# A graph network's edge scores: one running line per partition becomes four strands, batches of 8 become 16, the key ring goes from two to three

### What does this kernel compute?

```python
q = (x @ Wq_w + Wq_b)[dst]
k_base = k_node[src] + k_rel[edge_type] + Wk_b
score_base = jnp.sum(q * k_base, axis=-1)
scores = (score_base[:, None] + q @ v_rule.T) * scale
...
proj = jnp.einsum('nd,rdo->nro', x, W_r)
msg = proj[src, edge_type] * attn_mean[:, None]
```

### What does the change do?

Each partition's 784 columns are cut into four strands of 196 columns. A step of the running query row now takes four columns at once, one of each strand, so there are 196 steps of 128 x 656 floats, each as a product and a sum (two instructions), in place of 784 steps of two halves of 128 x 82. A batch is 4 steps, so 16 columns; there are 48 such batches and two of 8. Four query rows per partition are gathered at the start instead of one. Keys lie in a ring of three buffers, the loaded rows and the query rows in rings of two. All 784 columns of indices are converted once, ahead of the gathers. GpSimd waits for `used` of the batch three back, the sync queue for the last step of the batch two back. The stage's loops over batches (VectorE, GpSimd, sync) are unrolled in the program. The work on TensorE and ScalarE stays.

```diff
--- before.py
+++ after.py
@@ -18,6 +18,7 @@
 EFULL = N_EDGES // NC
 EREST = N_EDGES - EFULL * NC
 U = 8
+KRING = 3
 STEPS = NC // (2 * U)
 PAD_NODE = NP - 1
 WIDE = 1024
@@ -2371,55 +2372,59 @@
     banks, wide = 8, TYPES * D // 8
     assert STEPS == NB - 1
     with Space(nc, name) as s:
-        krow = s.sb("krow", [P, 2, U, D])
-        zrow = s.sb("zrow", [P, 2, U, QROW])
-        qrow = s.sb("qrow", [P, 2, U, QROW])
-        prod = s.sb("prod", [P, U, D])
-        pick = s.sb("pick", [P, U, TYPES])
-        part = s.sb("part", [P, 2, U])
-        idx = s.sb("idx", [P, 2, U], I32)
-        first = s.sb("first", [P, 1], I32)
+        krow = s.sb("krow", [P, KRING, WIDTH, D])
+        zrow = s.sb("zrow", [P, 2, WIDTH, QROW])
+        qrow = s.sb("qrow", [P, 2, WIDTH, QROW])
+        begin, kept = s.sb("begin", [P, STRANDS, QROW]), s.sb("kept", [P, STRANDS, QROW])
+        prod = s.sb("prod", [P, WIDTH, D])
+        pick = s.sb("pick", [P, WIDTH, TYPES])
+        part = s.sb("part", [P, 2, WIDTH])
+        idx = s.sb("idx", [P, NC], I32)
+        first = s.sb("first", [P, STRANDS], I32)
         fed = s.sb("fed", [P, P])
         proj = s.sb("proj", [P, TYPES * D])
         bank = [s.ps(f"bank{k}", [P, wide]) for k in range(banks)]
-        vs, fi, fg = s.sem("vs"), s.sem("fi"), s.sem("fg")
+        vs, headed, begun, indexed = s.sem("vs"), s.sem("headed"), s.sem("begun"), s.sem("indexed")
+        stepped, used = s.sem("stepped"), s.sem("used")
         feed, multiplied, copied = s.sem("feed"), s.sem("multiplied"), s.sem("copied")
         stored = [s.sem(f"stored{h}") for h in range(2)]
-        idx_ready, got, zgot, used = ([s.sem(f"{n}{h}") for h in range(2)] for n in ("idx", "got", "zgot", "used"))
+        got, zgot = [s.sem(f"got{r}") for r in range(KRING)], [s.sem(f"zgot{h}") for h in range(2)]
+
+        def landed(k):
+            return 16 * STRANDS * sum(b - a for a, b in TURNS[k % KRING:k + 1:KRING])
+
         with s.block() as block:
             @block.vector
             def _(eng):
                 v = nc.vector
                 chain = Chain(eng, vs)
-                chain(v.tensor_copy(first[:], g.dst[:, 0:1]))
-                for h in range(2):
-                    v.tensor_copy(idx[:, h], g.src[:, U * h:U * h + U]).then_inc(idx_ready[h], 1)
-                v.tensor_copy(part[:, 0, 0:1], g.dst[:, 0:1]).then_inc(fi, 1)
-                eng.wait_ge(fg, 16)
-                for i in range(STEPS):
-                    chain.loop(i, 2 * (2 * U + 6))
-                    for h in range(2):
-                        c = bass.ds(i * 16 + 8 * h, U)
-                        hold(eng, zgot[h], i * 16 + 16)
-                        for u in range(U):
-                            for f in range(2):
-                                if u:
-                                    chain.until(1)
-                                w = slice(f * QROW // 2, (f + 1) * QROW // 2)
-                                prev = qrow[:, h, u - 1, w] if u else qrow[:, 1 - h, U - 1, w]
-                                chain.add(v.scalar_tensor_tensor(qrow[:, h, u, w], prev, order.keep[:, bass.ds(i * 16 + 8 * h + u, 1)],
-                                                                 zrow[:, h, u, w], ALU.mult, ALU.add))
-                        chain.until()
-                        hold(eng, got[h], i * (16 * U) + 16 * U)
-                        chain.add(v.tensor_tensor(prod[:], krow[:, h], qrow[:, h, :, 0:D], ALU.mult))
-                        chain.add(v.tensor_tensor(pick[:], bc_mid(g.iota[:, 0:TYPES], U), bc_last(g.type[:, c], TYPES), ALU.is_equal))
-                        chain(v.tensor_copy(qv[:, :, c].rearrange("p a j -> p j a"), qrow[:, h, :, D + TYPES:QROW]))
-                        chain.add(v.tensor_reduce(part[:, 0], prod[:], AX, ALU.add))
-                        chain(v.tensor_tensor(pick[:], pick[:], qrow[:, h, :, D:D + TYPES], ALU.mult))
-                        chain(v.tensor_reduce(part[:, 1], pick[:], AX, ALU.add))
-                        v.tensor_tensor(base[:, c], part[:, 0], part[:, 1], ALU.add).then_inc(used[h], 1)
-                        hold(eng, used[h], i + 1)
-                        v.tensor_copy(idx[:, h], g.src[:, bass.ds(i * 16 + 16 + 8 * h, U)]).then_inc(idx_ready[h], 1)
+                v.tensor_copy(first[:], strands(g.dst[:, 0:NC], 0, 1)[:, :, 0]).then_inc(headed, 1)
+                v.tensor_copy(idx[:], g.src[:, 0:NC]).then_inc(indexed, 1)
+                eng.wait_ge(begun, 16 * STRANDS)
+                last = begin[:]
+                for k, (lo, hi) in enumerate(TURNS):
+                    n, r, h = STRANDS * (hi - lo), k % KRING, k % 2
+                    eng.wait_ge(zgot[h], 16 * (k // 2 + 1))
+                    q, z = by_strand(qrow[:, h, 0:n]), by_strand(zrow[:, h, 0:n])
+                    for u in range(hi - lo):
+                        if lo + u:
+                            eng.wait_ge(stepped, lo + u)
+                        chain(v.tensor_tensor(kept[:], last, bc_last(by_step(order.keep[:])[:, lo + u], QROW), ALU.mult))
+                        v.tensor_tensor(q[:, :, u], kept[:], z[:, :, u], ALU.add).then_inc(stepped, 1)
+                        last = q[:, :, u]
+                    kind = strands(g.type[:], lo, hi)
+                    chain(v.tensor_tensor(by_strand(pick[:, 0:n]), g.iota[:, 0:TYPES].unsqueeze(1).unsqueeze(1).to_broadcast([P, STRANDS, hi - lo, TYPES]),
+                                          bc_last3(kind, TYPES), ALU.is_equal))
+                    eng.wait_ge(stepped, hi)
+                    chain.add(v.tensor_tensor(pick[:, 0:n], pick[:, 0:n], qrow[:, h, 0:n, D:D + TYPES], ALU.mult))
+                    chain.add(v.tensor_copy(qv.rearrange("p a (c j) -> p c j a", c=STRANDS)[:, :, lo:hi], q[:, :, :, D + TYPES:QROW]))
+                    eng.wait_ge(got[r], landed(k))
+                    chain(v.tensor_tensor(prod[:, 0:n], krow[:, r, 0:n], qrow[:, h, 0:n, 0:D], ALU.mult))
+                    chain.add(v.tensor_reduce(part[:, 1, 0:n], pick[:, 0:n], AX, ALU.add))
+                    chain(v.tensor_reduce(part[:, 0, 0:n], prod[:, 0:n], AX, ALU.add))
+                    v.tensor_tensor(strands(base, lo, hi), part[:, 0, 0:n].rearrange("p (c u) -> p c u", c=STRANDS),
+                                    part[:, 1, 0:n].rearrange("p (c u) -> p c u", c=STRANDS), ALU.add).then_inc(used, 1)
+                    eng.wait_ge(used, k + 1)
 
             @block.tensor
             def _(pe):
@@ -2463,24 +2468,28 @@
 
             @block.gpsimd
             def _(pool):
-                pool.wait_ge(fi, 1)
-                nc.gpsimd.indirect_dma_start(out=qrow[:, 1, U - 1, :], out_offset=None, in_=g.table_q,
-                                             in_offset=bass.IndirectOffsetOnAxis(ap=first[:, 0:1], axis=0)).then_inc(fg, 16)
-                for i in range(STEPS):
-                    for h in range(2):
-                        hold(pool, idx_ready[h], i + 1)
-                        for u in range(U):
-                            nc.gpsimd.indirect_dma_start(out=krow[:, h, u, :], out_offset=None, in_=g.table_k,
-                                                         in_offset=bass.IndirectOffsetOnAxis(ap=idx[:, h, u:u + 1], axis=0)).then_inc(got[h], 16)
+                pool.wait_ge(headed, 1)
+                for c in range(STRANDS):
+                    nc.gpsimd.indirect_dma_start(out=begin[:, c, :], out_offset=None, in_=g.table_q,
+                                                 in_offset=bass.IndirectOffsetOnAxis(ap=first[:, c:c + 1], axis=0)).then_inc(begun, 16)
+                pool.wait_ge(indexed, 1)
+                for k, (lo, hi) in enumerate(TURNS):
+                    if k >= KRING:
+                        hold(pool, used, k - KRING + 1)
+                    for u in range(hi - lo):
+                        for c in range(STRANDS):
+                            j = c * STRIDE + lo + u
+                            nc.gpsimd.indirect_dma_start(out=krow[:, k % KRING, c * (hi - lo) + u, :], out_offset=None, in_=g.table_k,
+                                                         in_offset=bass.IndirectOffsetOnAxis(ap=idx[:, j:j + 1], axis=0)).then_inc(got[k % KRING], 16)
 
             @block.sync
             def _(sp):
-                z = g.spread_q[0:EP, :].rearrange("(p j) w -> p (j w)", j=NC)
-                for i in range(STEPS):
-                    for h in range(2):
-                        hold(sp, idx_ready[h], i + 1)
-                        sp.dma_start(zrow[:, h].rearrange("p u w -> p (u w)"),
-                                     z[:, bass.ds(i * (2 * U * QROW) + h * U * QROW, U * QROW)]).then_inc(zgot[h], 16)
+                z = g.spread_q[0:EP, :].rearrange("(p c j) w -> p c (j w)", c=STRANDS, j=STRIDE)
+                for k, (lo, hi) in enumerate(TURNS):
+                    if k >= 2:
+                        sp.wait_ge(stepped, TURNS[k - 2][1])
```

(2 more changed lines are left out.)

### What does the profiler show before the change?

One profiled execution on the slowest core, in us unless ns is written; L12 is line 12 of the kernel. 1 busy time (PEld: TensorE's weight loads), 2 busy tenths in 40 slices (PEclk: granted clock), 3 DMA queues, 4 the chain that ended last, 5 costly groups with the idle time before them and its releaser, 6 DMA issues. The chain is left out here.

```text
span 8054.2 us, 28049 instructions
## 1 busy us (share of the span) xinstructions
PE 1049.1 (13%) x4502; PEld 696.7 (9%) x4502; DVE 4038.4 (50%) x8039; ACT 762.4 (9%) x1695; POOL 5141.0 (64%) x4956
## 2 busy tenths in 40 slices
PE   7500001700000000000025554000000001000000
PEld 5500001600000000000022221000000001000000
DVE  8974447844444333333335665668333334245255
ACT  1011112300000010000013332000000003000002
POOL 0067771067777757777755666667777766767764
PEclk9998555955555555555567887555555555555555
DMA  2080000024333323333325665332333321233232
GB/s 50 1 328 8 2 2 9 16 53 108 98 98 97 96 85 104 93 94 94 94 65 198 249 252 210 101 101 76 104 94 94 94 84 51 83 94 110 83 106 60
DMA packets 556796, 772.01 MB, mean 96 GB/s; under 512 B 122155, under 2 KB 433249, under 8 KB 537033
## 3 DMA queue, kind: packets, MB, share of 16 engines
q1 hardware_dynamic: 379284, 375.57, 14.6%
q0 software_dynamic: 159120, 283.64, 13.9%
q10 hardware_dynamic: 18210, 111.02, 3.6%
HBM read 357.68 MB, written 412.16 MB: 96 GB/s over the span
## 5 line engine op out<-in xcount | busy, mean ns | idle before, releaser
L2473 POOL DMA_INDIRECT l2s_krow<-table_k,l2s_idx x784 | 771.2, 984 | 433.8 <-issue 254.6
L927 POOL DMA_INDIRECT l2z_rows<-proj,l2z_idx x784 | 847.2, 1081 | 255.6 <-issue 243.7
L927 POOL DMA_INDIRECT l1z_rows<-table,l1z_idx x784 | 826.4, 1054 | 280.6 <-issue 246.6
L776 POOL DMA_INDIRECT l3z_rows<-table,l3z_idx x784 | 804.2, 1026 | 303.3 <-issue 237.4
L927 POOL DMA_INDIRECT l0z_rows<-table,l0z_idx x784 | 833.6, 1063 | 257.0 <-issue 246.6
L1916 POOL DMA_INDIRECT first_sj<-scores,first_atdst x544 | 558.7, 1027 | 182.5 <-issue 182.5
L2410 DVE SCALAR_TENSOR_TENSOR l2s_qrow<-l2s_qrow,g_dokeep,l2s_zrow 128x82 f32<-128x82 f32 x1568 | 369.3, 299 | 210.4 <-DVE l2s_qrow L2410 133.7
L2428 PE MATMUL l2s_bank<-l2o_wr,l2s_fed 128*128 128x512 f32 x800 | 409.3, 670 | 316.6 <-ACT l2s_fed L2452 203.2
L752 DVE SCALAR_TENSOR_TENSOR l3z_acc<-l3z_acc,l3z_xx,l3z_msg 128x128 f32<-128x128 f32 x784 | 277.9, 354 | 324.3 <-DVE l3z_acc L752 189.4
L960 DVE TENSOR_TENSOR l1z_msg<-l1z_rows,l1z_factors 128x1024 f32<-128x1024 f32 (+1 forms) x50 | 60.0, 1200 | 648.6 <-DMA l1z_rows<-table,l1z_idx 648.6
L960 DVE TENSOR_TENSOR l2z_msg<-l2z_rows,l2z_factors 128x1024 f32<-128x1024 f32 (+1 forms) x50 | 60.0, 1200 | 599.0 <-DMA l2z_rows<-proj,l2z_idx 598.6
(11 more groups left out here) (581 smaller groups left out, 5193.8 us busy)
## 6 DMA issues: line engine op xcount, KB each, us to landing
proj<-l2s_proj ACTq DMA_DIRECT2D x100, 1024.0 KB
spread_q<-prep_zero SPq DMA_DIRECT2D x98, 656.0 KB
l2s_zrow<-spread_q SPq DMA_DIRECT2D x98, 656.0 KB
prefix<-l0z_acc SPq DMA_DIRECT2D x196, 256.0 KB
prefix<-l1z_acc SPq DMA_DIRECT2D x196, 256.0 KB
prefix<-l2z_acc SPq DMA_DIRECT2D x196, 256.0 KB
prefix<-l3z_acc SPq DMA_DIRECT2D x48, 1040.0 KB
l0z_rows<-table,l0z_idx POOLq DMA_INDIRECT x784
```

The source lines that it names most:

```text
L776: nc.gpsimd.indirect_dma_start(out=rows[:, k % RING, u, :], out_offset=None, in_=table, in_offset=bass.IndirectOffsetOnAxis(ap=idx[:, lo + ...
L927: nc.gpsimd.indirect_dma_start(out=rows[:, k % RING, c * (hi - lo) + u, :], out_offset=None, in_=table, in_offset=bass.IndirectOffsetOnAxi ...
L2473: nc.gpsimd.indirect_dma_start(out=krow[:, h, u, :], out_offset=None, in_=g.table_k, in_offset=bass.IndirectOffsetOnAxis(ap=idx[:, h, u:u ...
```

### How long did it take before?

| | before |
|---|---|
| time, median of 3 runs | 8062.68 us (8051.15 to 8071.29) |
| time of the profiled execution | 8056.19 us |
| span of its profile | 8054.2 us |
| GpSimd (POOL) busy | 5141.0 us, 64% |
| VectorE (DVE) busy | 4038.4 us, 50% |
| TensorE (PE) busy | 1049.1 us, 13% |
| ScalarE (ACT) busy | 762.4 us, 9% |

### Did it help?

The edit saved 0.73% of the run time.

| | before | after |
|---|---|---|
| median of 10 runs | 8058.18 us (8032.11 to 8077.36) | 8001.5 us (7956.52 to 8032.11) |
| time of the profiled execution | 8056.19 us | 7973.05 us |
| span of its profile | 8054.2 us | 7971.3 us |

The ratio of after to before is 0.9927, with a 95% interval of 0.9907 to 0.9948: the kernel became faster by about 57 us. The forecast was 118 us and a range of 7890 to 7985 us; the time lies above it.

The account below looks back on a forecast made before the run. The prediction took the changed stage to be bound by the GpSimd-VectorE loop, then by GpSimd's gathers alone: about 1090 us in place of 1208, so 8062.7 - 118 = 7945 us, between 7890 and 7985, with 0.95 for faster.

Parts of the forecast that it names:

- the conversion of indices: Changed stage: GpSimd waited 179.2 us for VectorE to convert indices; taken out of the loop, this wait goes.
- The estimate of 0.85 us for a step's operation: Changed stage, VectorE: each 128x656 operation takes 0.85 us, between 696 and 1227 ns; 8 in a batch take 6.8 us.
- the new bound: Changed stage: VectorE needs some 16 us for 16 columns, under 20 us or more of gathers, so GpSimd becomes the bound.
- the shape of the sum: Changed stage: 784 gathers are 1083 us; with four first rows and tail about 1090 in place of 1208 us.
- 1071 ns and a gap of 311: Pace borrowed from the next stage's unrolled gathers, which never wait for VectorE: 1.38 us each, 1083 us for 784.
- the tail of 2 us: End of the changed stage: a slightly longer tail, 2 us, added to the gathers' 1083 us.
- the 1208 us: Length of the changed stage before the change, which about 1090 us was to replace, so 118 us go.
- the forecast's bad case: Doubled query-row loads compete with projection stores; at 45 us each, batches every 26 us, stage 1274 us, time 8129 us.
- dismissed in one sentence: Projections beside the changed stage: TensorE is idle before the stage ends, so they don't set its length.

### Why was the prediction right in direction and too large?

**What was right.** That GpSimd and VectorE held each other up through the conversion of indices, and that this wait would go. It went entirely: GpSimd's idle time in the stage fell from 433.8 to 238.9 us, what is left being the gap of 0.30 us behind each of 784 gathers. The estimate of 0.85 us for a step's operation (842 ns measured) and that VectorE wouldn't be the new bound (it waits 457 us for keys) held, and so did the shape of the sum, since nothing but the gathers' pace set the stage's length.

**The step that failed.** The forecast gave a gather 1071 ns and a gap of 311, the means of the next stage, since those gathers "never wait for VectorE". Measured are 1149 ns and a gap of 305, and with them the gathers run over 1138 us in place of 1083. These 55 us are nearly all of the miss (forecast 118 us, measured 57). The other 6 are small terms: the gathers started 8.9 us later than before, not 5; the tail of 2 us didn't come; and the 1208 us from which the forecast subtracts are 4 above the 1203.8 between the first and the last gather.

**The main cause.** A gather waits for VectorE without any semaphore: if it starts under a VectorE operation that has both operands in SBUF, it ends 0.82 us after that operation, however long it is (only gathers that started within 0.04 us of the operation's start escaped). The change made such operations longer: steps of 0.84 us in place of 0.30, a product of 2.29 us in place of 1.23. By pairing ends in the trace, 161 us of the gathers' time are such holds, 31 us before the change. This was then shown on the chip. With the product replaced by a reduction of the same length but one operand, the mean gather fell from 1149 to 1067 ns and the stage's gathers from 1138 to 1075 us, as was expected of this cause (to the microsecond by some luck, for a second bound lies close by). To see it in the kernel's time, the exchange between TensorE and ScalarE that computes the projections was cut down in two kernels, so that it couldn't set the end of the stage: with the changed VectorE program the kernel took 7993.4 us, with product and steps replaced by reductions 7947.1. The next stage, from which the figure of 1071 ns was taken, keeps its factors and the products that its running sums add up in PSUM, so its long operations have one SBUF operand each and don't hold gathers: in its first part 73 gathers started under one and took 0.953 us at most. Later ones take up to 1.94 us, but none of them ends 0.81 to 0.83 us behind the operation under which it starts; they belong to the slower pace told of below. That was the difference that the forecast didn't look at.

The Trainium skill, "SBUF — State Buffer", section "Who interferes with whom", says that a VectorE instruction with two SBUF inputs contends with a GpSimd instruction that reads SBUF, and that `tensor_reduce` never does. The trace agrees: 3.06 us under the product, 0.94 us under a reduction of 2.28 us. The same section also reports that `tensor_tensor` did not stall DMAs in a probe; for gathers, which take their indices from SBUF, the measurement here decides, and they are held. Whether it is the reading of the indices that is held, no run tests.

**What 1071 ns really are.** With holds taken away, in part or nearly all, the gathers didn't come down to 0.94 + 0.30 = 1.24 us but to 1.37 us each, in all four kernels in which product, steps or both were replaced (1074 to 1077 us for 784), also with the projections' exchange gone. This 1.37 is no steady pace. Where nothing holds them, gathers start 1.25 to 1.28 us apart at first, and later ones 1.40 to 1.41 us, in this stage as in the next; with product and steps replaced the change comes after some 175 gathers. With the steps left to hold them and only the product replaced, the gathers start 1.37 us apart up to about the 620th, and 1.40 us only from there. In each of these kernels the gathers got 23 or 24 us ahead of a pace of 1.40 us before they fell to it, and 784 x 1.40 less 23 is 1075 us: so taking away one kind of hold or both gave the same. In the changed kernel the holds keep them at 1.45 us, above this bound. The forecast's pace, then, was near the least that the gathers allow, and its stage was never to be had with holds on top. What sets the 1.40 us wasn't found. It isn't straight-line code, as the prediction's word "unrolled" suggests: the loops of the kernel before are loops of Python, so its program has an instruction for each gather already, and what the description of the change says of unrolling is no difference between the two.

**What the parts are worth.** With one running line and the old steps, but the ring of three, batches of 16 and the indices converted once, the kernel took 8016.1 us (ratio 0.9954, 0.9930 to 0.9979). The whole change has 0.9927 (0.9907 to 0.9948). By these ratios about six tenths of the gain are from rings, batches and indices; the intervals overlap, so a gain of the strands by themselves isn't shown. They trade one cost for another: their long operations hold gathers (mean 1149 ns against 1058), while the short steps leave VectorE idle for 320 us ahead of them and make GpSimd wait 85 us.

**What the forecast's bad case missed.** It feared the loads of query rows. The real danger was the projections, dismissed in one sentence because TensorE is idle well before the stage ends. In the three kernels in which product, steps or both were replaced and the projections ran as usual, ScalarE often stood idle for 4.3 to 5.7 us ahead of a copy, the projections lasted to about 5600 us instead of 4844, and the kernel took 8167 to 8187 us. Not the stores' bandwidth did it: with the exchange cut down, all 100 stores of 1 MB were out at about 4710 us beside freely running gathers. That the exchange by semaphores becomes slow while gathers run without pause is what these runs have in common; its mechanism stays open.

### What carries over to other kernels?

Where GpSimd's gathers set the pace, look at every VectorE operation beside them: one with two SBUF operands can hold a gather for its whole length, so size counts. In these traces an operation with an operand in PSUM and a reduction held none, and the steps of 0.30 us, 1568 of them, held gathers for 9 us in all. When a duration is borrowed from another stage, compare first what the other engines do there, operand by operand and not by busy share. And before a bound is taken away, see how near the next two are: here a second one stood 63 us below, and an engine that looked idle could become the end of the stage.

### What did the runs show of the hardware?

- A gather of 128 rows takes 0.94 us and 0.30 us behind it alone, and gathers that nothing holds start 1.25 to 1.28 us apart for some 175 gathers, then 1.40 to 1.41 us apart (784 of them ran over 1073.9 to 1076.7 us in four kernels with different work on VectorE). With both product and steps replaced and the projections as usual, the time from the end of a batch's last gather to VectorE's next use of it was 1.5 to 1.7 us in 44 of 50 batches, so no long queue of transfers had built up.
- In stretches in which gathers follow each other without being held, at some 1.27 us apart as at 1.40, waits on semaphores whose work was long done ended late, in steps of about 0.7 us: 1.10 us between chained VectorE operations, 4.3, 5.0 or 5.7 us ahead of ScalarE's copies of banks long computed. In the two kernels with the exchange cut down, where ScalarE did little but issue stores, an issue took 0.326 us (median) with the gathers held and 0.699 us, up to 1.454, without.
